# An expert layer on one core: the router's weights travel with the scattered rows, and a block's results are weighted on their way out of PSUM

**Trace summary.** The page is one execution under the profiler, slowest core; times in us unless marked ns, Lnnn a source line. Parts: engine busy times, 40 slices in busy tenths (PEclk is TensorE's granted clock), DMA queues, the critical chain, the costliest instruction groups (busy, mean ns, idle before and its releaser), DMA issues.

```text
span 1373.4 us, 37709 instructions
## 1 busy us (share of the span) xinstructions
PE 1271.8 (93%) x10935; PEld 1057.4 (77%) x10935; DVE 1113.2 (81%) x3120; ACT 822.4 (60%) x2077; POOL 924.6 (67%) x1426
## 2 busy tenths in 40 slices
PE   6999999999999999999999999999999799999540
PEld 5888878888888888878887878888878699998430
DVE  7889888898989898988989898888966355555397
ACT  5666666666666666666666666666654355555210
POOL 3445667677676867677776867676685277777665
PEclk9999999999999999999999999999999899999875
DMA  8710102012020202022020202021120466664154
GB/s 245 227 65 33 56 21 81 34 67 100 0 101 6 94 17 83 23 77 72 28 101 0 101 15 85 19 81 35 68 102 30 130 195 191 189 179 123 47 171 150
DMA packets 88440, 118.29 MB, mean 86 GB/s; under 512 B 9652, under 2 KB 52327, under 8 KB 88384
## 3 DMA queue, kind: packets, MB, share of 16 engines
q1 hardware_dynamic: 79296, 100.67, 23.5%
q0 software_dynamic: 9088, 16.94, 3.6%
HBM read 50.13 MB, written 61.08 MB: 81 GB/s over the span
## 4 chain that ended last, share of the span: by engine, by line
PE 63%; DVE 22%; issue 6%; DMA 3%; POOL 3%; DVEq 1%; SPq 0%; ACT 0%; POOLq 0%
PE head_banks L1532 11%; PE bank L1543 9%; PE bank L1553 8%; PE bank L1456 7%; PE bank L1457 7%; PE bank L1458 7%; DVE pairs L1145 5%; DVE pairs L1141 5%; PE head_banks L1783 3%; PE bank L1783 2%; DVE A L1167 2%; DMA pairs<-y_dram 2%; DVE pairs L1150 2%; PE bank L1494 2%; PE bank L1495 2%
## 5 line engine op out<-in xcount | busy, mean ns | idle before, releaser
L1456 PE MATMUL bank<-h_hi,big 128*128 128x256 f32 x768 | 237.2, 309 | 3.2 <-DVE h_lo L992 2.8
L1141 DVE TENSOR_TENSOR_SCAN pairs<-pairs 128x128 f32<-128x128 f32 x512 | 230.1, 489 | 2.4 <-issue 0.4
L1532 PE MATMUL head_banks<-pairs 64*128 64x128 f32 x2048 | 225.8, 297 | 3.2 <-DVE A L1167 1.9
L1543 PE MATMUL bank<-A,shared 128*64 128x256 f32 (+1 forms) x2048 | 223.0, 339 | 0.2 <-POOL A L497 0.2
L1145 DVE TENSOR_TENSOR_SCAN pairs<-pairs,cap 128x128 f32<-128x128 f32 x512 | 219.9, 469 | 0.0
L497 POOL TENSOR_SCALAR_AFFINE_SELECT A<-A 128x256 f32<-128x256 f32 x256 | 113.7, 444 | 154.8 <-ACT A L801 153.8
L1457 PE MATMUL bank<-h_lo,big 128*128 128x256 f32 x768 | 216.8, 282 | 0.0
L1458 PE MATMUL bank<-h_hi,big 128*128 128x256 f32 x768 | 216.4, 282 | 0.0
L1532 PEld LDWEIGHTS head_banks<-pairs 64*128 64x128 f32 x2048 | 155.5, 186 | 60.2 <-issue 41.6
L673 POOL DMA_INDIRECT y_dram<-pairs,y_row x156 | 154.2, 989 | 70.5 <-issue 47.0
L1167 DVE COPY_PREDICATED A<-causal,head_banks 128x384 f32<-128x384 int32 x256 | 149.8, 585 | 63.7 <-PE head_banks L1532 63.4
(11 more groups left out here) (196 smaller groups left out, 2819.2 us busy)
## 6 DMA issues: line engine op xcount, KB each, us to landing
rows_dram<-pad_row SPq DMA_DIRECT2D x17, 2080.0 KB, 8.2
ga_all<-rows_dram SPq DMA_DIRECT2D x39, 260.0 KB
pairs<-y_dram SPq DMA_DIRECT2D x16, 512.0 KB, 3.7
pairs<-in_L_ffn_gate_w_dram SPq DMA_DIRECT2D x39, 128.0 KB
pairs<-in_L_ffn_up_w_dram SPq DMA_DIRECT2D x39, 128.0 KB
ga_all<-in_L_ffn_down_w_dram SPq DMA_DIRECT2D x39, 128.0 KB
mod_rows<-mod_rows_dram SPq DMA_DIRECT2D x32, 128.0 KB, 3.2
h_all<-h_tile SPq DMA_DIRECT2D x16, 256.0 KB
```

Source lines behind the costliest of these rows:

```text
L1141: v.tensor_tensor_scan(F[:, par, cols], ga_t[:, par, cols], ga_t[:, par, cols], 1.0, ALU.mult, ALU.min)
L1456: t.matmul(dst, hi, m_hi, start=True, stop=False)
L1532: last = t.matmul(S[:, h, c * P:(c + 1) * P], keys[rows, :], queries[rows, :], start=True, stop=True)
L1543: last = t.matmul(O[h * DK:(h + 1) * DK, k * P:T], v_sb[:, k, vcols], blocks.rearrange("p c t -> p (c t)"), start=(k == 0), stop=(k == CHU ...
```

**Starting point.**

| What | Value |
|---|---|
| Time, median of 3 runs (lowest to highest) | 1371.21 us (1370.53 to 1371.8) |
| The profiled execution: its own time | 1375.14 us |
| The profiled execution: its span | 1373.4 us |
| Mean granted PE clock over the span | 0.973 of full |
| Busy over the span: PE, DVE, ACT, POOL | 93%, 81%, 60%, 67% |
| First indirect DMA of results, last one | 1092.5 us, 1293.0 us |
| First and last instruction of `combine` start | 1299.1 us, 1365.4 us |

**Computes.**

```python
scores, indices = jax.lax.top_k(probs, TOP_K)
scores = scores / jnp.sum(scores, axis=-1, keepdims=True)
...
combined = jnp.einsum('tei,eih,te->th', g * u, down_w, w)
return shared + combined.reshape(b, s, h)
...
x = x + gb * _L0_ffn_ref(h, ...)
```

**Change tried.** A row grows from 130 to 132 floats and carries the token's two weights, put in by a second ACT instruction beside the first expert. `wts` holds one round only. In a block, DVE picks each row's weight with two small instructions (`y_part`: the first weight where the block's expert is the token's first, the second where it is not) and their sum (`y_wt`), and takes over from ACT the way out of PSUM: `y_weighted` multiplies the down result by `y_wt`, broadcast over the 128 features. After every fourth block DVE gates one of the 11 early shared results and adds it to `xs` (`add_shared`: two instructions of 128x512 with both operands in SBUF). In the tail a step is an addition of the two result rows, for the last five steps an addition of the shared result, and the multiplication by the gates, all on DVE in 128x512; POOL adds to `xs` alone. `y_in` has four buffers, so four loads are issued before the first `combine`. The order of `combine` and `sh_times` on DVE changes too.

```diff
-ROW = D + 2
+ROW = D + 2 + TOP
...
-        y_in = pairs[:, 0:2048].rearrange("p (u n k d) -> p u n k d", u=2, n=ST, k=TOP)
+        y_in = pairs[:, 0:4096].rearrange("p (u n k d) -> p u n k d", u=RING, n=ST, k=TOP)
...
+            for j in range(RING):
+                load_y(j)
+            for j in range(RING, STEPS):
+                load_y(j)
+                store_out(j - RING)
+            for j in range(STEPS - RING, STEPS):
+                store_out(j)
...
-            pool.wait_ge(s_gb, 16)
+            pool.wait_ge(s_added, EARLY)
 
             def finish(j, u):
-                alone(s_comb, j + 1)
...
-                g.tensor_tensor(a4, a4, gate, ALU.mult).then_inc(s_gated, 1)
                 alone(s_gated, j + 1)
                 rows = xs[:, ds(j * ST, ST), :]
                 g.tensor_tensor(rows, rows, acc[:, u, :, :], ALU.add).then_inc(s_fin, 1)
...
-                a.activation(token_rows[:, :, D + 1], top_f[:, :, 0], ACT.Copy).then_inc(s_e0, 1)
+                a.activation(token_rows[:, :, D + 1], top_f[:, :, 0], ACT.Copy)
+                a.activation(token_rows[:, :, D + 2:ROW], wts[:, :, :], ACT.Copy).then_inc(s_e0, 1)
...
+                for t, same in ((0, ALU.is_equal), (1, ALU.not_equal)):
+                    v.scalar_tensor_tensor(y_part[:, u, t, :], erows[:, u, :, D + 1], block_e[:, ds(m, 1)],
+                                           erows[:, u, :, D + 2 + t], same, ALU.mult)
...
+                v.tensor_tensor(y_wt[:, u, :], y_part[:, u, 0, :], y_part[:, u, 1, :], ALU.add)
...
+            def add_shared(j):
+
                 alone(s_xcp, j + 1)
-                if not (isinstance(k, int) and k == 0):
+                dve.wait_ge(s_gb, 16)
+                step = h_all[:, ds(j * STEP, STEP)]
+                step4 = step.rearrange("p (b a d) -> p b a d", b=STEP // T, a=CHUNKS)
+                v.tensor_tensor(step4, step4, gates_of(j), ALU.mult).then_inc(s_part, 1)
+                alone(s_part, j + 1)
+                rows = xs[:, ds(j * ST, ST), :].rearrange("p n d -> p (n d)")
+                v.tensor_tensor(rows, rows, step, ALU.add).then_inc(s_added, 1)
+
+            def combine(j):
+
+                u = j % 2
+                alone(s_rin[j % RING], 16 * len(range(j % RING, BLOCKS, RING)) + 16 * (j // RING) + 16)
+                if j >= 2:
                     alone(s_fin, j - 1)
...
+                v.tensor_tensor(acc[:, u, :, :], y_in[:, j % RING, :, 0, :], y_in[:, j % RING, :, 1, :], ALU.add).then_inc(s_comb, 1)
+                alone(s_comb, j + 1)
+                if j >= EARLY:
+                    alone(s_xcp, j + 1)
+                    v.tensor_tensor(flat, flat, h_all[:, ds(j * STEP, STEP)], ALU.add).then_inc(s_part, 1)
+                    alone(s_part, j + 1)
+                a4 = acc[:, u, :, :].rearrange("p (b a) d -> p b a d", a=CHUNKS)
+                v.tensor_tensor(a4, a4, gates_of(j), ALU.mult).then_inc(s_gated, 1)
...
+            def y_weighted(k, j):
+                m, u, half, turn = unit(k, j)
+                alone(s_id, m + 1)
+                alone(s_dn, m + EARLY + 1)
+                if begun(turn):
+                    alone(s_ysc[u], turn * 16 * BT)
+                v.tensor_tensor(y_out[:, u, :, :], DN[half][:, 0:BT * D].rearrange("p (n d) -> p n d", n=BT),
+                                y_wt[:, u, :].rearrange("p (n a) -> p n a", a=1).broadcast_to([P, BT, D]), ALU.mult).then_inc(s_yo, 1)
...
                     y_rows_out(k, j + 1)
+                    y_weighted(k, j)
+                add_shared(k)
...
-            combine(0, 0, 0)
-            combine(1, 1, 0)
-            for j in range(EARLY + 3, STEPS):
+            y_weighted(TURNS, 2)
+            for j in range(TURNS, EARLY):
+                add_shared(j)
+            for j in range(EARLY + 2, STEPS):
+                sh_times(j - 2, j % 2)
                 sh_low(j, j % 2)
-                sh_times(j - 1, (j - 1) % 2)
-                for n in range(2):
-                    m = (j - EARLY - 2) * 2 + n
-                    combine(m, n, m // 2)
+            combine(0)
+            sh_times(STEPS - 2, STEPS % 2)
+            combine(1)
             sh_times(STEPS - 1, (STEPS - 1) % 2)
-            for m in range((STEPS - EARLY - 2) * 2, STEPS):
-                combine(m, m % 2, m // 2)
+            for j in range(2, STEPS):
+                combine(j)
```

More of the change, by code:

```diff
@@ L174, in block_kernel @@
         y_row = sb("y_row", [P, RING, BT], i32)
+        y_part = sb("y_part", [P, RING, TOP, BT])
+        y_wt = sb("y_wt", [P, RING, BT])
         held = sb("held", [P, E])
@@ L461, in _, with load_y @@
             y_steps = y_dram.rearrange("(t k) d -> t k d", k=TOP)
-            def load_y(j, u, k):
-                if not (isinstance(k, int) and k == 0):
-                    sp.wait_ge(s_comb, j - 1)
-                sp.dma_start(y_in[:, u, :, :, :], y_steps[ds(j * STEP, STEP), :, :].rearrange(
-                    "(p n) k d -> p n k d", n=ST)).then_inc(s_yin[u], 16)
+            def load_y(j):
+                if j >= RING:
+                    sp.wait_ge(s_comb, j - RING + 1)
+                sp.dma_start(y_in[:, j % RING, :, :, :], y_steps[ds(j * STEP, STEP), :, :].rearrange(
+                    "(p n) k d -> p n k d", n=ST)).then_inc(s_rin[j % RING], 16)
             def store_out(j):
@@ L749, in write_last_first_expert @@
                 sc.wait_ge(s_pick, ROUNDS)
-                a.activation(new_rows[:, :, D + 1], top_f[:, :, 0], ACT.Copy).then_inc(s_e0, 1)
+                a.activation(new_rows[:, :, D + 1], top_f[:, :, 0], ACT.Copy)
+                a.activation(new_rows[:, :, D + 2:ROW], wts[:, :, :], ACT.Copy).then_inc(s_e0, 1)
             def sh_high(j, u):
@@ L907, in silus @@
                     a.activation(silu[:, i, 0:width], GU[i][0][:, 0:width], ACT.Silu).then_inc(s_silu, 1)
-            def copy_y_out(k, j):
-                v, u, half, turn = unit(k, j)
-                sc.wait_ge(s_dn, v + EARLY + 1)
-                if begun(turn):
-                    sc.wait_ge(s_ysc[u], turn * 16 * BT)
-                a.activation(y_out[:, u, :, :], DN[half][:, 0:BT * D].rearrange("p (n d) -> p n d", n=BT), ACT.Copy).then_inc(s_yo, 1)
             for j in range(2):
@@ L933, in _ @@
             silus(BLOCKS - 2, BLOCK)
-            copy_y_out(TURNS, 0)
             sc.wait_ge(s_h2, ROUNDS * 16)
@@ L1109, in weigh @@
                                 top_f[:, :, :].rearrange("p n (t a) -> p t n a", a=1).broadcast_to([P, TOP, PT, E]), ALU.is_equal)
-                v.tensor_tensor(wts[:, ds(r * PT, PT), :], top[:, :, 0:TOP],
+                v.tensor_tensor(wts[:, :, :], top[:, :, 0:TOP],
                                 trec[:, :].rearrange("p (n a) -> p n a", a=1).broadcast_to([P, PT, TOP]), ALU.mult).then_inc(s_rt, 1)
@@ L1385, in y_rows_out, with gates_of @@
                     alone(s_ysc[u], turn * 16 * BT)
+                v.tensor_tensor(y_wt[:, u, :], y_part[:, u, 0, :], y_part[:, u, 1, :], ALU.add)
                 v.tensor_copy(y_row[:, u, :], y_known[:, u, :]).then_inc(s_id, 1)
-            def combine(j, u, k):
-                alone(s_yin[u], k * 16 + 16)
+            def gates_of(j):
+                return gb_all[:, ds(j * (STEP // T), STEP // T), :].rearrange("p (b a) d -> p b a d", a=1).broadcast_to(
+                    [P, STEP // T, CHUNKS, D])
@@ L1391, in combine @@
+            def add_shared(j):
                 alone(s_xcp, j + 1)
-                if not (isinstance(k, int) and k == 0):
-                    alone(s_fin, j - 1)
-                step = h_all[:, ds(j * STEP, STEP)].rearrange("p (n d) -> p n d", n=ST)
-                for t in range(TOP):
-                    for n in range(ST):
-                        ins = v.scalar_tensor_tensor(acc[:, u, n, :], y_in[:, u, n, t, :],
-                                                     wts[:, ds(j * ST + n, 1), t:t + 1].rearrange("p a b -> p (a b)"),
-                                                     step[:, n, :] if t == 0 else acc[:, u, n, :], ALU.mult, ALU.add)
-                    if t == 0:
-                        ins.then_inc(s_part, 1)
-                        alone(s_part, j + 1)
@@ L1427, in _ @@
             y_rows_out(TURNS, 1)
+            y_weighted(TURNS, 0)
             sh_low(EARLY, EARLY % 2)
```

26 lines of the change are left out of this document (5 added, 21 removed).

**Effect.** The edit saved 1.5% of the run time.

| | Before | After |
|---|---|---|
| Time, median (lowest to highest) | 1371.51 us (1370.53 to 1372.37), 4 runs | 1350.2 us (1348.94 to 1352.62), 4 runs |
| Ratio after / before | | 0.9847, 95% interval 0.983 to 0.9864 |
| Profiled execution: its time, its span | 1375.14 us, 1373.4 us | 1352.62 us, 1350.3 us |
| PE, DVE, ACT, POOL busy | 93%, 81%, 60%, 67% | 94%, 84%, 60%, 68% |

The account below looks back on a forecast made before the run. Bounds taken: PE's cadence and POOL's later-ending scatters in the blocks, DVE and POOL taking turns in the tail. Terms 0 + 0 + 1.6 - 22.5 - 1.5 = -22.4 us from 1371.2 give 1348.8, 1349; range 1341 to 1358.

Parts of the forecast that it names:

- What bounds the kernel now: Whole kernel: PE always busy in the blocks, POOL's scatters end that stage, DVE and POOL take turns in the tail.
- Attention stage: 0: Attention stage: second ACT instruction at most 3.2 us, covered by waits for PE; wider rows cost no instruction; 0.
- Blocks: 0: Blocks: PE's cadence of 4.97 us unchanged; DVE's added 1.4 us a block fits its 1.88 us idle; 0.
- Scatters: +1.6: POOL's result scatters: first starts 0.1 us later, 22 add_shared products lengthen them by 1.5 us; +1.6 us.
- none lengthened: Rival on POOL's scatters: add_shared lengthens none, POOL's stage ends 1.5 us earlier, 1347.5 us; chance 0.07.
- most lengthened: Rival on POOL's scatters: add_shared lengthens most it meets, 15 of 22 at 0.45 us, 1354.5 us; chance 0.07.
- Tail: -22.5: Tail to DVE's last product: 43.2 us instead of 66.7, steps of 2.33 and 3.12, plus 1 for late loads.
- the forecast's own bounds: Total 1345 to 1355 us: full PE clock at tail's start 1.6 less, scatters -1.5 to +3, loads -1 to +3, attention up to +3.
- +1.0 for late loads: Tail: 1 us added for late loads; DMA needs 2.63 us a step against 2.33, four buffers hold 3 us reserve.
- End: -1.5: After the last combine: POOL's gate product, 1.27 us, and its 0.25 us hand-over are gone; -1.5 us.
- DMA ends the tail (1355): Rival in the tail: loads and stores at 253 GB/s set steps of 3.1 us, total 1355 us; chance 0.16.
- No exclusion (1342): Rival in the tail: DVE and POOL don't exclude each other, DMA bounds steps at 2.63 us, 1342 us; chance 0.07.

Follow-up runs that it names:

- e4: Changed kernel with POOL's tail addition to xs cut to 4 columns of one row a partition: 1346.48 us, ratio 0.9795 to the kernel before.
- e5: Changed kernel with DVE adding to xs itself and POOL doing nothing in the tail: 1351.06 us, ratio 0.9828 to the kernel before.
- e1: Changed kernel without the second ACT instruction per attention round, rows still 132 floats: 1349.48 us, ratio 0.9838 to the kernel before.
- e2: Changed kernel with first expert and weights in one tile, copied by one ACT instruction: 1350.02 us, ratio 0.9841 to the kernel before.
- e11: Changed kernel with rows of 130 floats, without the weights and ACT's second instruction: 1347.86 us, ratio 0.9822 to the kernel before.
- e0: The changed kernel itself, run again as yardstick: 1350.58 us, ratio 0.9848 to the kernel before.
- e7: Changed kernel with one further 128x512 two-SBUF-operand product in three of four blocks, 27 in all: 1357.97 us, ratio 0.9883 to the kernel before.
- e6: Changed kernel with two instead of four buffers for the tail's loads: 1359.28 us, ratio 0.9894 to the kernel before.
- e3: Changed kernel with add_shared's two products cut to 4 columns with a constant: 1349.9 us, ratio 0.985 to the kernel before.

**Why the prediction was right.**

The forecast of -22.4 us stands against -23.1 between the two spans and -21.3 between the medians. The mechanism that carries it, DVE and POOL taking turns, is right; that the total is this close is partly luck, since two terms that it took too small (attention stage, scatters) are made up for by a tail term that it took too cautiously. By its own steps:

- **What bounds the kernel now**: right. DVE's taking turns with POOL in the tail is what e4 and e5 take away, and every long product goes with it.
- **Attention stage: 0.** Wrong by 3.8 us at the last row scatter and by 1.1 at the first result scatter. The step weighed the ACT instruction, which e1 and e2 show to cost nothing measurable, and passed over the rows' width with "cost SP and POOL no instruction". There is no instruction more, but POOL's products on the wider rows take 0.74 us instead of 0.69, and by e11 the width was the cause. The allowance of 0 to 3.2 held at the first block load in this profile (1.8 us) and not in e0's (3.7).
- **Blocks: 0.** Right. The first product of gate and up (L1357 on DVE) runs from 1085.8 to 1274.3 over 39 blocks, so PE's cadence is 4.96 us a block; the same measure gives 4.93 in the kernel before, and 4.94 to 5.03 in the other profiles except e7. DVE has 16.35 us of 20 where "some 17" stood, and PE waits 0.3 us for it in 180. `y_weighted` takes 0.69 with its broadcast operand, as taken.
- **Scatters: +1.6.** The mechanism was right, the size somewhat small. The row gave 0.07 us a product; 22 in the blocks cost 0.11 and 27 more 0.14, near the 0.12 of products met at random. The stage is 1.9 us longer in the profile after, 2.4 over all. The changed profile has 17 scatters above 0.98 us, 7 of them under a product of `add_shared`; "about ten" in all were expected. The Trainium skill's inference (SBUF — State Buffer, Who interferes with whom) that a `tensor_tensor` leaves descriptor generation alone would have this term at 0.1; the runs go against it, and both rivals on the scatters (none lengthened, most lengthened) fall: 7 scatters are lengthened by the 22 products.
- **Tail: -22.5.** Right: 43.2 us were worked out, 42.6 measured, with 2.33 against 2.27 and 3.12 against 3.07 us a step. In the early steps the pairing was as described, with the long product at 1.56 and not at 1.3 to 1.4. The slow start came too: shared step 15's last product ended 7.65 us into the tail (7.5 forecast) and step 2 at 9.05 (9.0). The clock was the reason, 0.50 of full at 1304 to 1306, but not by the working given. PE was to have been idle for over 4 us, and it had been idle for 2.08, after full clock up to then. Of the ten profiles with such a short pause four restarted at half clock and six at full. In e1 PE was granted 1.00 there, and step 2 ended at 7.5, the 1.6 us of the forecast's own bounds. That the half clock came in this profile is luck.
- **+1.0 for late loads**: not needed. DVE waited for DMA once, 2.5 us before the first step. In e6, with half the buffers, it waited 8.7 us in eight waits, 5.9 of them behind the first.
- **End: -1.5**: right, 7.6 to 6.1 us.
- **DMA ends the tail (1355)**: fell in the changed kernel, but the distance is small. The step of 3.1 us came from 253 GB/s in a stretch where nothing pressed; with DVE out of the way in e4, steps of 786 KB came every 2.1 us. A rate read where the engine is not the bound is no ceiling.
- **No exclusion (1342)**: fell. Its second half was measured: without exclusion (e4) the loads bound the tail, at 2.1 us a step and not 2.63. The prediction does not show how 1342 comes about; e4's ratio puts it at 1343.

Three readings of the prediction do not hold as written. Rows 7 give 0.482 us for 312 elements, 1.54 ns each and not "just over 1"; that rate, and the 0.53 us for 512 elements that the tail's step rests on, come out only if some 0.16 us, the length of the smallest instruction in rows 6, is taken off first. And 156 scatters have 155 distances: one comes every 1.294 us, 5.17 a block, not 1.285 and 5.14. The idle time of PE is the third, told above; and the fall of the clock that it leans on came 2.5 us after the idle began, not 3, by rows 10 (idle since 1290.64) and rows 1 (a mean of 0.59 in 1293 to 1294).

The load issue moved by 3.1 us (1295.24 to 1298.31), where +1.6 and "1296 to 1298" were forecast. Of the excess of 1.5, 1.1 is the attention stage's and 0.4 the scatters'. The tail stayed 1.6 us below its term (allowance included), and the first result was used 0.5 us sooner after the load's issue; so the total comes out closer than its terms do, by luck.

**What to carry to other kernels.**

Where DVE and POOL take turns, as here, a step costs nearly the sum of both engines' instructions: 2.27 us of 2.64 with two products on DVE, 3.07 of 3.33 with three. Count instructions with two SBUF operands on both, and either give all of them to one engine (e5) or make fewer. After such a change look at what stands just behind: here loads at 2.1 us under a step of 2.27, visible only once the step was emptied. And cost a wider row or tile by who reads and writes it in the stages beside, here POOL's products on the rows, not only by the instructions that it adds.

**What the runs showed of the hardware.**

- A 128x512 product on DVE with both operands in SBUF takes 0.69 us alone and 1.56 to 1.58 when POOL's addition of 128x512 runs; that addition takes 1.26 us alone and 1.47 against DVE. Three such operations in turn on DVE alone (2.19 us) are faster than two on DVE and one on POOL (2.27).
- A scatter on POOL takes 0.97 us. If it starts under such a product on DVE, it ends 1.53 us after the product's start, so it takes up to 1.49 us; one in e7 reaches 1.90. Under a product that reads PSUM it stays at 0.97 (88 of 88 in the changed kernel).
- PE's clock at a restart differs from one execution to another after nearly the same pause. Ahead of shared step 15 PE stood idle for 2.08 us in the changed kernel, 1.96 in e5, 2.13 in e4 and 2.36 in e3, and restarted at half clock (1.2 GHz). In e1 it stood for 1.61, in e0 for 2.02, in e7 for 2.10, in e2 for 2.21, in e6 for 2.35 and in e11 for 2.80 us, and was granted full clock (2.4 GHz) behind. It makes 1.5 us in the tail.
- Rows of 528 instead of 520 bytes made a stage of 1000 us longer by some 4 us, with 13 waits of PE for one DVE product as its mark. POOL's products of 128x256 on these rows take 0.73 to 0.74 us instead of 0.69; why they do is open.
